# A cast moved from ScalarE to VectorE, two buffers unshared and two groups of loads re-placed, in a two-layer transformer kernel

## The chip, the cores and the metric

The kernel runs on one core of one Trainium2 chip. The metric is the device time of one launch in microseconds. A core has five engines that run their own instruction streams and meet at semaphores: PE (TensorE, matrix products), VectorE (DVE), ScalarE (ACT), POOL (GpSimd) and SP (SyncE), which here issues every DMA.

## The reference

The input is x, 32 sequences of 256 tokens with 128 channels, f32. Four stages follow each other, each with a residual and a layer norm:

```python
x = _layernorm(x + _L0_attn_ref(x, ...))  # 16 heads of 8; softmax(q k / sqrt(8) - slope_h |i - j|) v; out projection
x = _layernorm(x + _L0_ffn_ref(x, ...))   # 8 experts, top 2 of softmax; silu(x w1) * (x w3) @ w2; plus a shared expert
x = _layernorm(x + _L1_attn_ref(x, ...))  # 44 fixed offsets: softmax of q[n] . k[n - off] + bias, sum of v[n - off]; sigmoid gate; out projection
x = _layernorm(x + _L1_ffn_ref(x, ...))   # 8 experts, top 2 of logits; one linear map each
```

## The kernel before

One sequence (256 tokens) is one unit of work, and the work on a sequence is cut into stages that run in different passes of one software pipeline. In pass t, stage s works on sequence t - LAG[s]. A1 (q, k, v of the first attention) has lag 0, S (scores, for the row maxima) and M lag 1, A2 (scores again, exponent, product with v) and A3 lag 2, B (first experts) 3, C1 (offset attention: scores and weights) 4, C2 (its product with v) 5, D (second experts) 6, D2 7. So a pass in the middle of the run works on eight sequences. There are 39 passes. A1 runs in passes 0 to 31 and C2 in passes 5 to 36.

Inside a pass each engine has its own order of steps, written out by hand in the table ORDER; all waits are on semaphores with counts, so an engine stands still where its next step's inputs are late, whatever else it could do.

The scores need q and k in more than bf16's precision. So q and k (tile qk, f32, 128x512) are split in three bf16 parts in the tile parts: hi on ScalarE (L674 to L677), then rest = qk - hi on VectorE in place (L919), then mid = bf16(rest) (the cast, step A1.mid, on ScalarE at L681, between the exponents A2.exp.10 and A2.exp.11), then lo = rest - mid on VectorE (L930). Each part goes to DRAM (d_parts, step A1.part, L331) and comes back spread over 96 partitions in the tile stack (step A1.rows, L338 and L343). In the next pass, PE multiplies stacks into scores, one head at a time: S.s.k writes one of two PSUM banks, VectorE's S.max.k (L1027) takes row maxima out of it, and S.s.k+2 waits for S.max.k.

C1 and C2 share buffers. POOL's C1.prod (L1098, eight a pass) writes products of q and shifted k into prod; PE sums them (C1.sc, L581); the softmax weights go through DRAM (d_w) and come back by DMA as wb (steps C1.wb and C2.wb, L368), on top of prod; VectorE multiplies wb by shifted v in place (C2.pv, L939); POOL adds halves in two additions C2.add.0 and C2.add.1 (L1090); PE adds the rest up (C2.sm, L463). There are two such tiles, prod[0] and prod[1], for even and odd sequences.

POOL starts its first addition of a pass when VectorE's products C2.pv.0 to C2.pv.3 are done. On VectorE these stand ahead of A1.v (L924), S.max.6 and S.max.7, and then the gate ranking G.rank (L867 to L883) and, later, G.weigh (L893 to L905).

SP loads constants in four groups: a first group, the score tables, the group consts (19 loads, semaphore ld_const) behind the last DMA of pass 0, and the expert weights (three loads, ld_expert) behind the last DMA of pass 1. PE waits for ld_const in M.mT of pass 1, its last step there.

Of the kernel before, what the change touches and what calls it, by code (L numbers as in the profile page):

```python
# [55 lines left out]
    "act": """  # L56
        A1.qk  A2.exp.0 A2.exp.1 A2.exp.2 A2.exp.3 A2.exp.4 A2.exp.5 A2.exp.6 A3n.nm C2n.nm A2.exp.7 B.xT
        A2.exp.8 A2.exp.9 D.xT B2.nm A2.exp.10 A1.mid A2.exp.11 C1.xT A2.exp.12 G.ge D2.nm A2.exp.13 C1.qk A2.exp.14
        A2.exp.15 B.cT B.ab.0 B.ab.1 C1.vg A3.cp B.ab.2 B.ab.3 B.ab.4 C1.sc B.ab.5 B.ab.6 C1.exp B.ab.7 A3.aT B.ab.8
        C1.wT M.mT""",  # L60
    "dve": """
        S.max.0 S.max.1 B2.res D2.mom S.max.2 N.root.0 S.max.3 N.root.1 N.root.2 S.max.4 N.root.3 S.max.5 A1.rest
        C2.pv.0 C2.pv.1 C2.pv.2 C2.pv.3 A1.v S.max.6 S.max.7 G.rank C2.pv.4 A1.lo C2.pv.5 C2.pv.6 C2.pv.7 G.weigh
        D.acc.0 S.max.8 D.acc.1 C2.gt S.max.9 S.max.10 B.wu.0 B.wu.1 S.max.11 D.acc.2 B.wu.2 C2.res S.max.12
        S.max.13 A3.rec B.wu.3 A3.num S.max.14 B.wu.4 C1.mx B.wu.5 S.max.15 B.wu.6 C1.sum A3.res B.wu.7 B.wu.8
# [38 lines left out]
def network(nc, A, out):  # L104
# [4 lines left out]
    with ctx:  # L109
# [77 lines left out]
        scs = wT  # L187
        wb = prod
        pv = wb
# [30 lines left out]
        actA1 = steps("actA1", "q k hi*2")  # L220
        actMid = steps("actMid", "mid")
        actM = steps("actM", "mT")
# [6 lines left out]
        actG = steps("actG", "ge")  # L229
        dveA1, dveS = steps("dveA1", "rest v lo"), steps("dveS", "max*16")  # L230
        dveA3 = steps("dveA3", "rec num*2 " + LN)
# [67 lines left out]
        def _(sp):  # L299
# [12 lines left out]
            def one(t):  # L312
                r = stages(t)
                for what, n in ORDER["sp"]:
                    if what == "X.xT" and (e := r["X"]) is not None:
                        sp.wait_ge(peA1.sem, peA1.count(e - 1, "v"))
                        sp.dma_start(xT[:], A["xT"][:, e * T:e * T + T]).then_inc(ld_xT, 16)
# [4 lines left out]
                    if what == "A1.part" and (e := r["A1"]) is not None:  # L322

                        if n == 0:
                            sp.wait_ge(ld_stack, dma_count(e - 1, N_STACK))
                            sp.wait_ge(actA1.sem, actA1.count(e, "hi", 1))
                        elif n == 1:
                            sp.wait_ge(actMid.sem, actMid.count(e, "mid"))
                        else:
                            sp.wait_ge(dveA1.sem, dveA1.count(e, "lo"))  # L330
                        sp.dma_start(d_parts[:, n].rearrange("s p n -> p s n"), parts[:, :, n, :]).then_inc(st_part[n], 16)  # L331
# [30 lines left out]
                    for half, st in enumerate(("C1", "C2")):  # L362
                        if what == st + ".wb" and (e := r[st]) is not None:

                            if half == 0:
                                sp.wait_ge(st_w, dma_count(e))
                                sp.wait_ge(peC1.sem, peC1.count(e, "sc"))
                            sp.dma_start(wb[e % 2][:, 8 * half:8 * half + 8, :].rearrange("p s n -> p (s n)"),  # L368
                                         bass.AP(d_w.tensor, 8 * half * T,
                                                 [[NS * T, H], [0, HD], [1, 8 * T]])).then_inc(ld_w[half], 16)  # L370
                    if what == "M.m" and (e := r["M"]) is not None:
                        sp.wait_ge(actM.sem, actM.count(e, "mT"))
                        sp.dma_start(stack[e % 3][ROW_M:ROW_M + 1, 0], mT[:]).then_inc(ld_m, 16)
                    if what == "D2.out" and (e := r["D2"]) is not None:
                        sp.wait_ge(actND.sem, actND.count(e, "nm", 1))
                        sp.dma_start(out_rows[:, e * TT:e * TT + TT, :], xout[:]).then_inc(st_out, 16)
                if t == 1:
                    for dst, name in expert_consts:
                        sp.dma_start(dst[:], A[name]).then_inc(ld_expert, 16)
                if t == 0:  # L380
                    for dst, name in consts:
                        sp.dma_start(dst[:], A[name]).then_inc(ld_const, 16)
                    sp.dma_start(identb[:].bitcast(U16), A["identb"]).then_inc(ld_const, 16)
                    for tt in range(TT):
                        for dst, name in ((bo0, "bo0"), (boc, "boc")):
                            sp.dma_start(dst[:, tt, :],
                                         bass.AP(A[name].tensor, 0, [[0, 128], [1, 128]])).then_inc(ld_const, 16)

# [5 lines left out]
        def _(pe):  # L394
# [12 lines left out]
            def one(t):  # L407
                r = stages(t)
                if t == 1:
                    pe.wait_ge(setup_dve, 12)  # L410
                if t == LAG["C1"]:
                    pe.wait_ge(setup_dve, SETUP_DVE)
                    pe.wait_ge(setup_act, SETUP_ACT)
                for what, n in ORDER["pe"]:
# [42 lines left out]
                    if what == "C2.sm" and (e := r["C2"]) is not None:  # L457
                        take(turn_bank("sm", 0), ("C2", dveC2, "gt", 0), t)
                        o = bTU[turn_bank("sm", 0)]
                        for p in range(2):  # L460
                            pe.wait_ge(poolC2.sem, poolC2.count(e, "add", p))
                            for x in range(4):
                                i = mm(o[:, 0:T], ident[:], pv[e % 2][:, 8 * p + x, :], start=(p == 0 and x == 0),  # L463
                                       stop=(p == 1 and x == 3))
# [109 lines left out]
                    if what == "C1.sc" and (e := r["C1"]) is not None:  # L574
# [3 lines left out]
                        for s in range(2):  # L578
                            for o2 in range(2):
                                for j in range(4):  # L580
                                    i = mm(b7[32 * j:32 * j + 32, s * T:s * T + T], hsum[:, o2, :],  # L581
                                           prod[e % 2][:, 2 * (4 * s + j) + o2, :], start=(s == 0 and o2 == 0), stop=o2 == 1,
                                           skip_group_check=True)
# [56 lines left out]
        def _(act):  # L640
# [142 lines left out]
        def _(dve):  # L783
# [125 lines left out]
            def one(t):  # L909
# [5 lines left out]
                for what, n in ORDER["dve"]:  # L915
# [4 lines left out]
                    if what == "A1.v" and (e := r["A1"]) is not None:  # L920
# [4 lines left out]
                                        bv0[:].rearrange("p t c -> p (t c)").rearrange("p (a r d) -> p a r d", r=2, d=HD),  # L925
                                        ALU.add).then_inc(dveA1.done("v"), 1)
                    if what == "A1.lo" and (e := r["A1"]) is not None:
                        dve.wait_ge(st_part[2], dma_count(e - 1))
                        dve.wait_ge(actMid.sem, actMid.count(e, "mid"))
                        v.tensor_tensor(parts[:, :, 2, :], rest[:], parts[:, :, 1, :],  # L930
                                        ALU.subtract).then_inc(dveA1.done("lo"), 1)
                    if what == "C2.pv" and (e := r["C2"]) is not None:
# [4 lines left out]
                        if n == 0:  # L937
                            dve.wait_ge(actC1.sem, actC1.count(e, "v"))
                        v.tensor_tensor(pv[e % 2][:, 2 * p:2 * p + 2, :], wb[e % 2][:, 2 * p:2 * p + 2, :], shifted(vC, p),  # L939
                                        ALU.mult).then_inc(dveC2.done("pv", n), 1)  # L940
# [132 lines left out]
        def _(pool):  # L1073
# [3 lines left out]
            def one(t):  # L1077
# [3 lines left out]
                for what, n in ORDER["pool"]:  # L1081
# [5 lines left out]
                    if what == "C2.add" and (e := r["C2"]) is not None:  # L1087

                        pool.wait_ge(dveC2.sem, dveC2.count(e, "pv", 4 * n + 3))
                        tt_(pv[e % 2][:, 8 * n:8 * n + 4, :], pv[e % 2][:, 8 * n:8 * n + 4, :], pv[e % 2][:, 8 * n + 4:8 * n + 8, :],  # L1090
                            ALU.add).then_inc(poolC2.done("add", n), 1)
                    if what == "C1.prod" and (e := r["C1"]) is not None:

                        if n == 0:
                            pool.wait_ge(actC1.sem, actC1.count(e, "k"))
                            pool.wait_ge(dveC2.sem, dveC2.count(e - 2, "gt"))
                        p = n
                        tt_(prod[e % 2][:, 2 * p:2 * p + 2, :], shifted(kC, p), qC[:].unsqueeze(1).to_broadcast([128, 2, T]),  # L1098
                            ALU.mult).then_inc(poolC1.done("prod", p), 1)
# [119 lines left out]
```

## Time and profile before

| what | value |
|---|---|
| time, median of 3 runs | 1566.44 us (1564.01 to 1566.7) |
| the profiled execution's own time | 1564.01 us |
| its span, from first to last instruction | 1562.2 us |
| mean granted TensorE clock | 0.975 of full speed |
| PE busy | 1472.7 us, 94% |
| VectorE busy | 1239.5 us, 79% |
| ScalarE busy | 933.9 us, 60% |
| POOL busy | 685.3 us, 44% |
| DMA engines, mean over the span | 115 GB/s |

The busy times are of one execution, and an engine counts as busy while an instruction of it is in flight, also when that instruction is being held up. Times inside the kernel are counted from the start of the span. Line numbers (L930) are those of the kernel before.

### The profile page before, as it was taken

What the parts mean: (1) busy time and instruction counts of PE and PEld (TensorE: products, weight loads), DVE (VectorE), ACT (ScalarE), POOL (GpSimd) and SP (SyncE); (2) the same over time, 40 slices, a digit from 0 to 9 for tenths busy, and PEclk for the clock granted to TensorE, in tenths of its full rate; (3) what the DMA queues carried; (4) which work ended last, traced back from release to release, by engine and by line L of the source; (5) the groups of instructions that cost most, each with busy time, mean ns of one, the idle gap of its engine ahead of it and who ended that gap; (6) DMA issues with size and microseconds to landing.
All of it is one profiled execution on the core that took longest, in us unless ns stands there. A gap on an engine that the chain in (4) does not pass through costs nothing.

```text
span 1562.2 us, 35071 instructions
## 1 busy us (share of the span) xinstructions
PE 1472.7 (94%) x12384; PEld 1171.0 (75%) x12384; DVE 1239.5 (79%) x3646; ACT 933.9 (60%) x1868; POOL 685.3 (44%) x644
## 2 busy tenths in 40 slices
PE   4899999999999999999999999999999999998855
PEld 2677788778778787788788778878887788776633
DVE  4567788888888888888888888888888888776656
ACT  1666756666666566666766666666566676654411
POOL 0024455554434455543445554334455543455531
PEclk9999999999999999999999999999999999999867
DMA  4324443344444334444443344344334434433321
GB/s 145 127 86 136 134 128 108 113 134 109 113 136 126 125 101 129 140 103 115 129 135 106 112 139 122 99 136 126 119 107 130 139 100 116 126 92 82 83 51 46
DMA packets 83563, 179.75 MB, mean 115 GB/s; under 512 B 9771, under 2 KB 65835, under 8 KB 66219
## 3 DMA queue, kind: packets, MB, share of 16 engines
q1 hardware_dynamic: 83390, 177.52, 39.9%
q8 instruction: 99, 1.62, 0.4%
q14 instruction: 74, 0.61, 0.1%
HBM read 151.80 MB, written 25.43 MB: 113 GB/s over the span
## 4 chain that ended last, share of the span: by engine, by line
PE 82%; DVE 8%; DMA 3%; issue 3%; POOL 2%; SPq 1%; ACT 1%; DVEq 0%; POOLq 0%; ACTq 0%
PE bTU L572 8%; PE bPV L543 8%; PE bPV L521 8%; PE bTU L573 8%; PE bS L560 7%; PE bTU L490 7%; PE bTU L463 6%; PE bTU L505 6%; PE b L581 4%; PE bS L563 3%; PE bTU L507 3%; PE b L454 2%; DVE mneg L1027 2%; PE b L437 1%; POOL prod L1098 1%
## 5 line engine op out<-in xcount | busy, mean ns | idle before, releaser
L1027 DVE TENSOR_REDUCE mneg<-bS 128x2 bf16<-128x512 f32 x512 | 339.6, 687 | 64.9 <-PE bS L563 63.4
L1090 POOL TENSOR_TENSOR prod<-prod 128x1024 f32<-128x1024 f32 x64 | 150.6, 2353 | 473.1 <-DVE prod L939 473.1
L1098 POOL TENSOR_TENSOR prod<-kC,qC 128x512 f32<-128x512 f32 x256 | 307.8, 1243 | 13.6 <-issue 13.6
L721 ACT ACTIVATE P<-bTU 128x512 f32<-128x512 f32 x512 | 287.7, 596 | 31.3 <-PE bTU L507 24.8
L1110 POOL TENSOR_TENSOR h<-ub,gBcb 128x256 f32<-128x256 f32 x256 | 183.8, 730 | 276.0 <-DVE ub L1040 264.7
L560 PE MATMUL bS<-stack 96*128 96x256 bf16 x1024 | 225.5, 279 | 15.9 <-DVE mneg L1027 7.8
L731 ACT ACTIVATE sil<-bTU,b 128x256 f32<-128x256 f32 x288 | 136.6, 475 | 155.5 <-PE bTU L573 148.3
L505 PE MATMUL bTU<-stack 97*128 97x256 bf16 x1024 | 215.2, 275 | 1.4 <-DMA stack<-mT 0.5
L563 PE MATMUL bS<-dist,identh 128*128 128x128 f16 x1024 | 200.1, 222 | 0.0
L507 PE MATMUL bTU<-dist,identh 128*128 128x128 f16 x1024 | 193.5, 220 | 0.0
L572 PE MATMUL bTU<-x1T,w 128*128 128x256 f32 x576 | 178.7, 392 | 1.1 <-DVE ub L1040 1.0
L573 PE MATMUL bTU<-x1T,w 128*128 128x256 f32 x576 | 171.3, 379 | 0.0
L939 DVE TENSOR_TENSOR prod<-prod,vC 128x512 f32<-128x512 f32 x256 | 161.5, 683 | 12.2 <-DMA prod<-d_w 12.2
L560 PEld LDWEIGHTS bS<-stack 96*128 96x128 bf16 x1024 | 101.4, 99 | 72.3 <-DVE mneg L1027 27.0
L505 PEld LDWEIGHTS bTU<-stack 97*128 97x128 bf16 x1024 | 102.9, 101 | 57.1 <-ACT P L721 27.0
L543 PE MATMUL bPV<-w,h 128*128 128x128 f32 x1152 | 142.4, 277 | 1.9 <-POOL h L1110 1.9
L490 PE MATMUL bTU<-ew,x3T 128*128 128x256 f32 x512 | 142.4, 405 | 0.4 <-DVE nDy L977 0.4
L543 PEld LDWEIGHTS bPV<-w,h 128*128 128x128 f32 x1152 | 134.5, 192 | 3.7 <-POOL h L1110 3.0
L521 PE MATMUL bPV<-P,Vz 128*32 128x256 f32 x2048 | 137.0, 385 | 0.2 <-ACT P L721 0.2
L977 DVE SCALAR_TENSOR_TENSOR nDy<-bTU,gc,nDy 128x128 f32<-128x128 f32 x448 | 126.1, 342 | 12.6 <-PE bTU L490 12.6
L1040 DVE SCALAR_TENSOR_TENSOR ub<-bTU,b,sil 128x256 f32<-128x256 f32 x256 | 116.9, 468 | 13.5 <-POOL h L1110 11.1
L463 PE MATMUL bTU<-prod,ident 128*128 128x256 f32 x512 | 118.4, 384 | 5.0 <-POOL prod L1090 5.0
(156 smaller groups left out, 2634.0 us busy)
## 6 DMA issues: line engine op xcount, KB each, us to landing
prod<-d_w SPq DMA_DIRECT2D x64, 1024.0 KB, 9.5
stack<-d_parts SPq DMA_DIRECT2D x192, 192.0 KB
gBcb<-d_cB SPq DMA_DIRECT2D x32, 1024.0 KB, 5.5
d_parts<-parts SPq DMA_DIRECT2D x96, 128.0 KB, 2.0
d_w<-wT SPq DMA_DIRECT2D x32, 256.0 KB, 2.1
xT<-in_xT SPq DMA_DIRECT2D x32, 128.0 KB, 2.3
x<-in_x SPq DMA_DIRECT2D x32, 128.0 KB, 2.2
out_x<-xout SPq DMA_DIRECT2D x32, 128.0 KB, 1.9
```

The lines of the kernel that those rows point to most:

```text
L490: i = mm(o[:, tt * T:tt * T + T], x3T[:, tt * 128:tt * 128 + 128], ew[:, 2 * n:2 * n + 2, :].rearrange("p x c -> p (x c)"), start=True, st ...
L505: mm(o[:, q], stack[e % 3][0:ROW_M + 1, 1, h, kt * 128:kt * 128 + 128], stack[e % 3][0:ROW_M + 1, 0, h, :], start=True, stop=False)
L507: i = mm(o[:, c], identh[:], dist[:], start=False, stop=True)
L521: i = mm(bPV[32 * j:32 * j + 32, half * T:half * T + T], Vz[e % 3][:, kt, 4 * j + rr, :], P[(4 * rr + j) % 8][:, kt, :], start=(rr == 0 an ...
L543: i = mm(bPV[:, tt * 128:tt * 128 + 128], h9[:, x, tt * 128:tt * 128 + 128], w2[:, expert(x), :], start=False, stop=(x == E), skip_group_c ...
L560: mm(o[:, qt * T:qt * T + T], stack[e % 3][0:ROW_M, 0, h, qt * 128:qt * 128 + 128], stack[e % 3][0:ROW_M, 1, h, :], start=True, stop=False)
L563: i = mm(o[:, c], identh[:], dist[:], start=False, stop=True)
L572: mm(bAB[:, 0:T], w13[:, x, 0, :], x1T[:], start=True, stop=True)
L573: mm(bAB[:, T:2 * T], w13[:, x, 1, :], x1T[:], start=True, stop=True).then_inc(peB.done("ab", n), 1)
L721: act_f(P[k % 8][:].rearrange("p a b -> p (a b)"), bTU[turn_bank("ST", k)][:], ACT.Exp, scale=SLOPES[head(k)]).then_inc(actA2.done("exp", ...
L1027: v.tensor_reduce(mneg[:, :, k], bS[k % 2][:].rearrange("p (a b) -> p a b", a=TT), op=ALU.max, axis=AX.X, negate=True).then_inc(dveS.done( ...
L1098: tt_(prod[e % 2][:, 2 * p:2 * p + 2, :], shifted(kC, p), qC[:].unsqueeze(1).to_broadcast([128, 2, T]), ALU.mult).then_inc(poolC1.done("pr ...
```

## The change

The diff makes four edits. The cast A1.mid goes from ScalarE to VectorE, right behind A1.v and ahead of S.max.6, as a tensor_copy of the same tiles; its semaphore count goes into VectorE's A1 steps. The pair of tiles prod[0] and prod[1], each used for products and weights in turn, becomes one tile prod for the products and one tile wb for the weights, with the waits that go with it. The expert loads go to the head of pass 1 on SP, and the constant loads are written behind the step A1.rows.2 of pass 0. PE's wait for the constants goes from M.mT of pass 1 to the head of pass 1.

```diff
     "act": """
-        A1.qk  A2.exp.0 ... A2.exp.9 D.xT B2.nm A2.exp.10 A1.mid A2.exp.11 C1.xT ...
+        A1.qk A2.exp.0 ... A2.exp.9 D.xT B2.nm A2.exp.10 A2.exp.11 C1.xT ...
     "dve": """
-        C2.pv.0 C2.pv.1 C2.pv.2 C2.pv.3 A1.v S.max.6 S.max.7 G.rank C2.pv.4 A1.lo C2.pv.5 C2.pv.6 C2.pv.7 G.weigh
+        C2.pv.0 C2.pv.1 C2.pv.2 C2.pv.3 A1.v A1.mid S.max.6 S.max.7 G.rank C2.pv.4 A1.lo C2.pv.5 C2.pv.6 C2.pv.7
...
-        prod = [sb(f"prod{i}", [128, NS, T]) for i in range(2)]
+        prod = sb("prod", [128, NS, T])
-        wb = prod
+        wb = sb("wb", [128, NS, T])
         pv = wb
...
@@ sync
                 for what, n in ORDER["sp"]:
+                    if t == 1 and (what, n) == ORDER["sp"][0]:
+                        for dst, name in expert_consts:
+                            sp.dma_start(dst[:], A[name]).then_inc(ld_expert, 16)
...
                             if half == 0:
                                 sp.wait_ge(st_w, dma_count(e))
-                                sp.wait_ge(peC1.sem, peC1.count(e, "sc"))
-                            sp.dma_start(wb[e % 2][:, 8 * half:8 * half + 8, :].rearrange("p s n -> p (s n)"),
+                                sp.wait_ge(dveC2.sem, dveC2.count(e - 1, "gt"))
+                            sp.dma_start(wb[:, 8 * half:8 * half + 8, :].rearrange("p s n -> p (s n)"),
...
+                    if t == 0 and (what, n) == ("A1.rows", 2):
+                        for dst, name in consts:
+                            sp.dma_start(dst[:], A[name]).then_inc(ld_const, 16)
...
-                if t == 1:
-                    for dst, name in expert_consts:
-                        sp.dma_start(dst[:], A[name]).then_inc(ld_expert, 16)
-                if t == 0:
-                    for dst, name in consts:
-                        sp.dma_start(dst[:], A[name]).then_inc(ld_const, 16)
...
@@ tensor
                 if t == 1:
+                    pe.wait_ge(ld_const, 16 * N_CONST)
                     pe.wait_ge(setup_dve, 12)
...
                         pe.wait_ge(dveS.sem, dveS.count(e, "max", 15))
-                        if e == 0:
-                            pe.wait_ge(ld_const, 16 * N_CONST)
@@ scalar
-                    if what == "A1.mid" and (e := r["A1"]) is not None:
-                        act.wait_ge(st_part[1], dma_count(e - 1))
-                        act.wait_ge(dveA1.sem, dveA1.count(e, "rest"))
-                        nc.scalar.copy(parts[:, :, 1, :], rest[:]).then_inc(actMid.done("mid"), 1)
@@ vector
+                    if what == "A1.mid" and (e := r["A1"]) is not None:
+                        dve.wait_ge(st_part[1], dma_count(e - 1))
+                        dve.wait_ge(dveA1.sem, dveA1.count(e, "rest"))
+                        v.tensor_copy(parts[:, :, 1, :], rest[:]).then_inc(dveA1.done("mid"), 1)
                     if what == "A1.lo" and (e := r["A1"]) is not None:
                         dve.wait_ge(st_part[2], dma_count(e - 1))
-                        dve.wait_ge(actMid.sem, actMid.count(e, "mid"))
+                        dve.wait_ge(dveA1.sem, dveA1.count(e, "mid"))
...
@@ gpsimd
                             pool.wait_ge(actC1.sem, actC1.count(e, "k"))
-                            pool.wait_ge(dveC2.sem, dveC2.count(e - 2, "gt"))
+                            pool.wait_ge(peC1.sem, peC1.count(e - 1, "sc"))
```

The other lines of the diff only drop the index e % 2 where prod, wb and pv are used, and move "mid" in the lists of steps.

## Rows read from the trace of the kernel before

**Rows 1.** The page: shares of the chain by engine; one costly group.

```profile
PE 82%; DVE 8%; DMA 3%; issue 3%; POOL 2%; SPq 1%; ACT 1%; DVEq 0%; POOLq 0%; ACTq 0%
...
L1027 DVE TENSOR_REDUCE mneg<-bS 128x2 bf16<-128x512 f32 x512 | 339.6, 687 | 64.9 <-PE bS L563 63.4
```

**Rows 2.** Timeline of VectorE, 700 to 748 us: start, duration, engine, line, operation.

```profile
723.73 0.69 DVE L1027 TENSOR_REDUCE mneg<-bS 128x2 bf16<-128x512 f32 x1
...
729.88 0.42 DVE L924 TENSOR_TENSOR Vz<-b,bv 128x256 f32<-128x256 f32 x1
730.22 1.28 DVE L1027 TENSOR_REDUCE mneg<-bS 128x2 bf16<-128x512 f32 x2
732.00 0.19 DVE L867 COPY gL<-b 128x32 f32<-128x32 f32 x1 [0.50 <-issue]
...
737.02 0.18 DVE L899 RECIPROCAL grec<-gsum 128x4 f32<-128x4 f32 x1
737.23 1.91 DVE L905 TENSOR_TENSOR gc<-gw,grec 128x32 f32<-128x32 f32 x1
```

**Rows 3.** Timeline of POOL, 655 to 790 us.

```profile
730.04 2.35 POOL L1090 TENSOR_TENSOR prod<-prod 128x1024 f32<-128x1024 f32 x1 [10.22 <-DVE prod L939]
736.74 2.35 POOL L1090 TENSOR_TENSOR prod<-prod 128x1024 f32<-128x1024 f32 x1 [4.34 <-DVE prod L939]
```

**Rows 4.** Timeline of PE, 716 to 764 us.

```profile
724.47 0.28 PE L560 MATMUL bS<-stack 96*128 96x256 bf16 x1
...
731.76 0.41 PE L437 MATMUL b<-ident,x 128*128 128x128 f32 x2
732.01 0.27 PE L560 MATMUL bS<-stack 96*128 96x256 bf16 x1
...
738.49 3.62 PE L463 MATMUL bTU<-prod,ident 128*128 128x256 f32 x16
```

**Rows 5.** Timeline of ScalarE, 700 to 748 us.

```profile
731.15 0.63 ACT L681 CAST parts<-qk 128x512 bf16<-128x512 f32 x1
...
732.21 0.37 ACT L688 COPY x2T<-b 128x256 f32<-128x256 f32 x1
```

**Rows 6.** Line 930 alone: count, duration in ns (least, median, most), starts, shapes.

```profile
L930 DVE TENSOR_TENSOR parts<-qk,parts x32: 679/684/693, 13.5 to 1320.3; 128x512 bf16<-128x512 f32 x32
```

**Rows 7.** Timeline of all engines, two other stretches.

```profile
776.04 2.36 POOL L1090 TENSOR_TENSOR prod<-prod 128x1024 f32<-128x1024 f32 x1 [11.14 <-DVE prod L939]
777.73 0.96 DVE L875 TENSOR_TENSOR gdf<-gL 128x256 f32<-128x256 f32 x1
...
1487.53 2.34 POOL L1090 TENSOR_TENSOR prod<-prod 128x1024 f32<-128x1024 f32 x1 [11.47 <-DVE prod L939]
1487.65 2.37 DVE L875 TENSOR_TENSOR gdf<-gL 128x128 f32<-128x128 f32 x1
```

**Rows 8.** Timeline of all engines, 0 to 76 us; SPq is SP's issue of a DMA.

```profile
17.04 1.19 PE L419 MATMUL b<-xT,wqk 128*128 128x256 f32 x2 [6.12 <-DMA xT<-in_xT]
...
18.02 1.06 PE L420 MATMUL b<-xT,wqk 128*128 128x256 f32 x2
...
24.06 0.37 PE L560 MATMUL bS<-stack 96*128 96x256 bf16 x1 [4.98 <-issue]
...
27.97 0.43 SPq L386 DMA_DIRECT2D boc<-in_boc  x1
...
54.51 0.69 DVE L930 TENSOR_TENSOR parts<-qk,parts 128x512 bf16<-128x512 f32 x1 [1.27 <-ACT parts L681]
...
66.90 0.28 PE L560 MATMUL bS<-stack 96*128 96x256 bf16 x1 [1.21 <-DMA stack<-d_parts]
```

**Rows 9.** The tile boc, the last of the constants: its two loads' landing.

```profile
DMA to landing us min/median/max: 2.9/3.7/4.4
```

**Rows 10.** DMA issues: the last expert load, its size and time from issue to landing.

```profile
ew<-in_ew SPq DMA_DIRECT2D x1, 512.0 KB, 9.6
```

**Rows 11.** Waits of SP's queue: total us, times, longest.

```profile
SPq L368 <- DMA d_w<-wT: 17.9, 32, 2.2
```

More of the change, by code:

```diff
@@ L56 @@
     "act": """
[L57 to L60, printed above, removed]
+        A1.qk A2.exp.0 A2.exp.1 A2.exp.2 A2.exp.3 A2.exp.4 A2.exp.5 A2.exp.6 A3n.nm C2n.nm A2.exp.7 B.xT A2.exp.8
+        A2.exp.9 D.xT B2.nm A2.exp.10 A2.exp.11 C1.xT A2.exp.12 G.ge D2.nm A2.exp.13 C1.qk A2.exp.14 A2.exp.15 B.cT
+        B.ab.0 B.ab.1 C1.vg A3.cp B.ab.2 B.ab.3 B.ab.4 C1.sc B.ab.5 B.ab.6 C1.exp B.ab.7 A3.aT B.ab.8 C1.wT M.mT""",
     "dve": """
         S.max.0 S.max.1 B2.res D2.mom S.max.2 N.root.0 S.max.3 N.root.1 N.root.2 S.max.4 N.root.3 S.max.5 A1.rest
-        C2.pv.0 C2.pv.1 C2.pv.2 C2.pv.3 A1.v S.max.6 S.max.7 G.rank C2.pv.4 A1.lo C2.pv.5 C2.pv.6 C2.pv.7 G.weigh
-        D.acc.0 S.max.8 D.acc.1 C2.gt S.max.9 S.max.10 B.wu.0 B.wu.1 S.max.11 D.acc.2 B.wu.2 C2.res S.max.12
+        C2.pv.0 C2.pv.1 C2.pv.2 C2.pv.3 A1.v A1.mid S.max.6 S.max.7 G.rank C2.pv.4 A1.lo C2.pv.5 C2.pv.6 C2.pv.7
+        G.weigh D.acc.0 S.max.8 D.acc.1 C2.gt S.max.9 S.max.10 B.wu.0 B.wu.1 S.max.11 D.acc.2 B.wu.2 C2.res S.max.12
         S.max.13 A3.rec B.wu.3 A3.num S.max.14 B.wu.4 C1.mx B.wu.5 S.max.15 B.wu.6 C1.sum A3.res B.wu.7 B.wu.8
@@ L220, in network @@
         actA1 = steps("actA1", "q k hi*2")
-        actMid = steps("actMid", "mid")
         actM = steps("actM", "mT")
@@ L229, in network @@
         actG = steps("actG", "ge")
-        dveA1, dveS = steps("dveA1", "rest v lo"), steps("dveS", "max*16")
+        dveA1, dveS = steps("dveA1", "rest v mid lo"), steps("dveS", "max*16")
         dveA3 = steps("dveA3", "rec num*2 " + LN)
@@ L326, in one @@
                             sp.wait_ge(actA1.sem, actA1.count(e, "hi", 1))
-                        elif n == 1:
-                            sp.wait_ge(actMid.sem, actMid.count(e, "mid"))
                         else:
-                            sp.wait_ge(dveA1.sem, dveA1.count(e, "lo"))
+                            sp.wait_ge(dveA1.sem, dveA1.count(e, ("mid", "lo")[n - 1]))
                         sp.dma_start(d_parts[:, n].rearrange("s p n -> p s n"), parts[:, :, n, :]).then_inc(st_part[n], 16)
@@ L366, in one @@
                                 sp.wait_ge(st_w, dma_count(e))
-                                sp.wait_ge(peC1.sem, peC1.count(e, "sc"))
-                            sp.dma_start(wb[e % 2][:, 8 * half:8 * half + 8, :].rearrange("p s n -> p (s n)"),
+                                sp.wait_ge(dveC2.sem, dveC2.count(e - 1, "gt"))
+                            sp.dma_start(wb[:, 8 * half:8 * half + 8, :].rearrange("p s n -> p (s n)"),
                                          bass.AP(d_w.tensor, 8 * half * T,
                                                  [[NS * T, H], [0, HD], [1, 8 * T]])).then_inc(ld_w[half], 16)
+                    if t == 0 and (what, n) == ("A1.rows", 2):
+                        for dst, name in consts:
+                            sp.dma_start(dst[:], A[name]).then_inc(ld_const, 16)
+                        sp.dma_start(identb[:].bitcast(U16), A["identb"]).then_inc(ld_const, 16)
+                        for tt in range(TT):
+                            for dst, name in ((bo0, "bo0"), (boc, "boc")):
+                                sp.dma_start(dst[:, tt, :],
+                                             bass.AP(A[name].tensor, 0, [[0, 128], [1, 128]])).then_inc(ld_const, 16)
                     if what == "M.m" and (e := r["M"]) is not None:
@@ L376, in one @@
                         sp.dma_start(out_rows[:, e * TT:e * TT + TT, :], xout[:]).then_inc(st_out, 16)
-                if t == 1:
-                    for dst, name in expert_consts:
-                        sp.dma_start(dst[:], A[name]).then_inc(ld_expert, 16)
-                if t == 0:
-                    for dst, name in consts:
-                        sp.dma_start(dst[:], A[name]).then_inc(ld_const, 16)
[L383 to L387, printed above, removed]
             passes(one)
@@ L462, in one @@
                             for x in range(4):
-                                i = mm(o[:, 0:T], ident[:], pv[e % 2][:, 8 * p + x, :], start=(p == 0 and x == 0),
+                                i = mm(o[:, 0:T], ident[:], pv[:, 8 * p + x, :], start=(p == 0 and x == 0),
                                        stop=(p == 1 and x == 3))
@@ L581, in one @@
                                     i = mm(b7[32 * j:32 * j + 32, s * T:s * T + T], hsum[:, o2, :],
-                                           prod[e % 2][:, 2 * (4 * s + j) + o2, :], start=(s == 0 and o2 == 0), stop=o2 == 1,
+                                           prod[:, 2 * (4 * s + j) + o2, :], start=(s == 0 and o2 == 0), stop=o2 == 1,
                                            skip_group_check=True)
@@ L938, in one @@
                             dve.wait_ge(actC1.sem, actC1.count(e, "v"))
-                        v.tensor_tensor(pv[e % 2][:, 2 * p:2 * p + 2, :], wb[e % 2][:, 2 * p:2 * p + 2, :], shifted(vC, p),
+                        v.tensor_tensor(pv[:, 2 * p:2 * p + 2, :], wb[:, 2 * p:2 * p + 2, :], shifted(vC, p),
                                         ALU.mult).then_inc(dveC2.done("pv", n), 1)
@@ L1089, in one @@
                         pool.wait_ge(dveC2.sem, dveC2.count(e, "pv", 4 * n + 3))
-                        tt_(pv[e % 2][:, 8 * n:8 * n + 4, :], pv[e % 2][:, 8 * n:8 * n + 4, :], pv[e % 2][:, 8 * n + 4:8 * n + 8, :],
+                        tt_(pv[:, 8 * n:8 * n + 4, :], pv[:, 8 * n:8 * n + 4, :], pv[:, 8 * n + 4:8 * n + 8, :],
                             ALU.add).then_inc(poolC2.done("add", n), 1)
@@ L1095, in one @@
                             pool.wait_ge(actC1.sem, actC1.count(e, "k"))
-                            pool.wait_ge(dveC2.sem, dveC2.count(e - 2, "gt"))
+                            pool.wait_ge(peC1.sem, peC1.count(e - 1, "sc"))
                         p = n
-                        tt_(prod[e % 2][:, 2 * p:2 * p + 2, :], shifted(kC, p), qC[:].unsqueeze(1).to_broadcast([128, 2, T]),
+                        tt_(prod[:, 2 * p:2 * p + 2, :], shifted(kC, p), qC[:].unsqueeze(1).to_broadcast([128, 2, T]),
                             ALU.mult).then_inc(poolC1.done("prod", p), 1)
```

## Prediction

> **What bounds the kernel now.** First the chain that ended last [rows 1]: 82% of it is PE, 8% VectorE, 3% DMA. So what does not make PE wait costs nothing, and each edit is asked where PE meets it. Then one steady pass, the one whose attention norms start near 718 us, engine by engine. On VectorE [rows 2] the reader is to see the place of the moved copy: right behind the V addition that starts at 729.88 and ahead of the pair of score maxima (S.max.6 and S.max.7) that starts at 730.22. On POOL [rows 3] the first C2 addition starts at 730.04, 0.18 us before that place, and lasts 2.35 us. On PE [rows 4] S.s.8, which needs S.max.6, starts at 732.01, straight behind C1's transposes. The pair of maxima takes 1.28 us, one alone 0.69 [rows 1, 2], so S.max.6 is done at 730.91, and S.s.8 has 1.1 us to spare. Last, the start of the program, where PE waits for loads and nothing else hides an edit.
>
> **The cast that changes engines.** ScalarE loses 32 casts of 0.63 us [rows 5]. Does PE get this back? In the pass shown the cast starts at 731.15 and the copy of x2T, which PE's C1.qk needs, at 732.21 [rows 5], 0.04 us after the two transposes it reads (731.76 plus 0.41) [rows 4]. So ScalarE was waiting for PE there, and I take a gain of 0; the dear end would be the cast's 0.5 us of ScalarE in each of 32 passes, 16 us.
>
> VectorE gains a copy 128x512, f32 to bf16, SBUF to SBUF. No row shows one. The nearest by tile and shape is the subtraction on the same tiles at 0.68 us [rows 6]; 0.3 us if two elements go at a time, 0.6 us if one. Alone that is less than the 1.1 us which S.s.8 can spare: price 0. But it starts 0.18 us behind POOL's addition, and VectorE beside a POOL addition is not always free. The multiplication with two SBUF operands of 32 elements (L905) starts at 737.23 and takes 1.91 us: it ends at 739.14, when POOL's second addition (736.74 plus 2.35) has ended [rows 2, 3]. The subtraction L875 does the same in two more places: over 1487.65 to 1490.02 with the addition at 1487.53 to 1489.87, and over 777.73 to 778.69 with the addition at 776.04 to 778.40 [rows 7]. It ends 0.15 us behind the addition with 128 elements and 0.29 us with 256, that is, it streams only when POOL lets go. The reciprocal at 737.02, one operand, goes through under the same addition in 0.18 us [rows 2].
>
> So is the copy of the held kind or of the passing kind? It has one operand, like the reciprocal; in tiles, shape and output it is nearest to the subtraction of two operands [rows 6]. The trace alone leaves it open, and both ends stay in the range. I take held, at 3 in 4, since a copy is the one operation that could fetch one operand as two streams.
>
> The Trainium skill, page "SBUF — State Buffer", section "SBUF: two separate sides", says that VectorE and GpSimd share a port pair under an exclusive lock, taken for a whole instruction by a GpSimd operation or by a VectorE operation with two SBUF inputs or in a two-port mode; the page "VectorE: DVE Perf Modes", section "The perf-mode tier table", puts an fp32 tensor_copy in SBUF in such a mode. By these the copy is held; the rows on L905 and L875 agree for two operands, and no row before shows the copy. By the pages the sum below comes to 1611, by the reciprocal's row to 1575.
>
> Held, the copy waits from 730.22 until 732.39 and then streams 0.29 us (two elements at a time, as 256 at L875) or 0.58 us: it ends at 732.68 or 732.97. The next VectorE instruction starts 0.08 us before the end of one (730.22, with the V addition ending at 730.30), so S.max.6 runs from 732.60 to 733.29. PE follows 0.05 us behind a maximum it waits for (one ends at 724.42, PE starts at 724.47), so S.s.8 starts at 733.34 in place of 732.01 [rows 2, 4]: 1.33 us a pass, 1.62 at the dear end. I take 1.33.
>
> What is late next: gate ranking (L867) goes from 732.00 to 733.8, 1.8 later, and so do the products behind it and POOL's second addition (it ends at 740.9). PE, itself 1.33 late, starts the eight sums of C2.sm at 739.82 and needs the second addition half-way through their 3.62 us, at 741.6 [rows 2 to 4]. There is room, so the slip does not grow. It repeats in each pass that has both a copy (passes 0 to 31) and a C2 addition (from pass 5): 27 passes, 27 x 1.33 = 35.9 us. PE is in no other wait there that could take it up.
>
> **The wait for constants.** PE now waits for all 19 constant loads ahead of pass 1, where before it did so at that pass's last step. The last one is issued at 27.97 and these land 2.9 to 4.4 us after issue, 3.7 in the middle [rows 8, 9]: 31.7. Queued behind the wait are A1.qk (17.04 to 19.08, 2.04 us) and S.s.0, which ran at 24.06 [rows 8]. Now A1.qk starts at 31.7 and S.s.0 at 33.7: 9.7 us late (8.9 to 10.4). All of pass 1 is behind it, and the stacks that pass 2 reads are built from it, so nothing hides it. In pass 1 the copy on VectorE adds some 0.4 us ahead of the third part. In pass 2 there is a gain: VectorE sat idle 1.27 us for the cast before its subtraction at 54.51, and this led to PE's wait of 1.21 us for the stack at 66.90 [rows 8]; the copy stands earlier on VectorE, so I take back 1.2. The sum for the start is 9.7 + 0.4 - 1.2 = 8.9 us, with 7 and 10.5 as ends.
>
> **The rest.** The three expert loads go from behind pass 1's last DMA to ahead of its first on SP's queue. They take some 0.43 us of issue each, like the load at 27.97 [rows 8], and land up to 9.6 us after issue [rows 10], so by 40. Queued behind them on SP are the stores and loads of the parts for pass 2; the first of these parts is ready only 4 us after PE's late A1.qk begins, at 35.7, and the rows load waits for the third, ready past 42. Price 0; without that cover, up to 5 us. They are first needed by PE in pass 3. The constant loads are issued at the same point of pass 0 as before: nothing stands between the two places in that pass. The separate buffers: SP's load of wb waits for a C2 step of the same pass in place of C1.sc; what ended that wait before was the store of the weights [rows 11], at the pass's end, later than either. POOL's products wait for C1.sc of the pass before, long done. Price 0.
>
> **Sum.** The profiled execution took 1564.01 us with a span of 1562.2. 1564.0 + 35.9 + 8.9 = 1608.8. The median of the runs shown is 2.4 us above that execution, which gives 1611.
>
> **Rivals.**
> Not held: the copy runs in 0.3 to 0.6 us like the reciprocal, S.max.6 ends at 731.5 at the latest, S.s.8 is not touched. Only the start is paid: 1566.4 + 8.9 = 1575. For it: one operand. Against it: shape and tiles.
> Held, and the slip grows: ranking is 1.8 us late while PE is 1.33 late; if a step between them (ScalarE's exponent of the gates, queued ahead of exp.13) has no room, PE loses the other 0.5 as well, 27 x 0.5 = 13: 1624. Against it: the room worked out above.
> The wait at the start is covered: constants land sooner, or pass 2's waits take the delay up. Then 1566.4 + 35.9 = 1602. Against it: pass 2 begins with a wait for stacks built out of pass 1.
> Faster: ScalarE's half microsecond per pass reaches PE, 16 us, and the copy is not held: 1566.4 + 8.9 - 16 = 1559. It decides if PE waits for ScalarE behind exp.10 for more than 8.9 / 32 = 0.28 us a pass; x2T's 0.04 us speaks against it.
>
> **How the numbers follow.** Held as priced 0.62, not held 0.20, slip grows 0.08, start covered 0.05, faster 0.05. The predicted time is the first, 1611, whose own range is 1604 to 1621 (start 7 to 10.5, copy 1.33 to 1.62). The range must reach to the case of the passing copy to leave out no more than 2 in 10: from 1573 to 1621. A change of 0.2%, 3 us, is about what a measurement of this kernel tells from none. Faster comes from the last rival alone, 0.05; same from a mix of it with less at the start, 0.02; slower 0.93.
>
> **What would show it.** In the changed profile the copy should last some 2.5 us from pass 5 on and end 0.3 us behind POOL's addition, and 0.3 to 0.7 us in passes 0 to 4; S.s.8 should start straight behind S.max.6, with PE waiting over 1 us, and a pass should take 1.3 us more. If the copy is short beside the addition, the first rival holds. At the start A1.qk of pass 1 should begin near 32 us and S.s.0 near 34. The prediction is wrong if PE's wait for S.max.6 stays absent, or if passes lengthen with a copy that is not held.

## The result and the profile after

The changed kernel takes 1642.1 us (median of 4 runs, 1639.1 to 1646.1); the kernel before takes 1566.6 us beside it. The ratio is 1.0487 [1.0456, 1.0516]: 4.9% slower. The direction was the one predicted, the size was not: 75.6 us were lost where 44.6 were forecast, and 1642 lies outside the range of 1573 to 1621. The profiled execution took 1645.5 us with a span of 1643.7, which is 81.5 us over that of before, and its mean granted TensorE clock is 0.952, where it was 0.975.

The page of the changed kernel first: the shares of the chain, the granted clock in 40 slices, and two groups, the second of them PE's score products with the idle time ahead of them. L1022 is the maxima line, L557 the first line of the score products.

```profile
PEclk9899999999999999999999999999999999999866
...
PE 78%; DVE 12%; DMA 4%; issue 2%; SPq 1%; ACT 1%; POOL 1%; POOLq 0%; DVEq 0%; ACTq 0%
...
L1022 DVE TENSOR_REDUCE mneg<-bS 128x2 bf16<-128x512 f32 x512 | 339.4, 686 | 74.4 <-PE bS L560 72.8
...
L557 PE MATMUL bS<-stack 96*128 96x256 bf16 x1024 | 227.0, 280 | 43.0 <-DVE mneg L1022 41.4
```

VectorE's share of the chain has grown from 8% to 12% [rows 1]. The last row says where: PE stood 41.4 us ahead of its score products, waiting for VectorE's maxima, where it stood 7.8 in the kernel before:

```profile
L560 PE MATMUL bS<-stack 96*128 96x256 bf16 x1024 | 225.5, 279 | 15.9 <-DVE mneg L1027 7.8
```

The 40 slices hide the rest, since a slice of 41 us rounds a dip of 3 us away.

Now the moved copy, as the tile parts shows it: duration in ns (least, median, most), first and last start, shapes.

```profile
L921 DVE CAST parts<-qk x32: 414/2462/2469, 13.1 to 1392.3; 128x512 bf16<-128x512 f32 x32
```

There are two durations: 0.41 us in the passes without a C2 addition, 2.46 us in those with one. The timeline around one of them, VectorE and POOL:

```profile
771.05 0.42 DVE L915 TENSOR_TENSOR Vz<-b,bv 128x256 f32<-128x256 f32 x1
...
771.21 2.36 POOL L1085 TENSOR_TENSOR wb<-wb 128x1024 f32<-128x1024 f32 x1 [10.22 <-DVE wb L934]
...
771.38 2.47 DVE L921 CAST parts<-qk 128x512 bf16<-128x512 f32 x1
...
773.77 1.28 DVE L1022 TENSOR_REDUCE mneg<-bS 128x2 bf16<-128x512 f32 x2
```

The copy starts 0.17 us behind the addition and ends at 773.85, 0.28 us behind the addition's end at 773.57. The maxima that stood right behind the V addition [rows 2] now follow the copy. This is the hold as it was priced.

PE's timeline in an earlier pass of the run, and then in the pass just shown (in brackets the idle time and what ended it):

```profile
585.81 0.28 PE L557 MATMUL bS<-stack 96*128 96x256 bf16 x1 [1.16 <-DVE mneg L1022]
...
586.50 0.65 PE L440 MATMUL b<-x2T,wc 128*128 128x256 f32 x2
586.99 0.59 PE L441 MATMUL b<-x2T,wc 128*128 128x256 f32 x2
587.51 1.07 PE L518 MATMUL bPV<-P,Vz 128*32 128x256 f32 x16
...
774.51 0.28 PE L557 MATMUL bS<-stack 96*128 96x256 bf16 x1 [1.17 <-DVE mneg L1022]
...
774.70 0.41 PE L557 MATMUL bS<-stack 96*128 96x256 bf16 x1
...
775.64 1.17 PE L440 MATMUL b<-x2T,wc 128*128 128x256 f32 x2
776.60 1.06 PE L441 MATMUL b<-x2T,wc 128*128 128x256 f32 x2
777.59 1.30 PE L518 MATMUL bPV<-P,Vz 128*32 128x256 f32 x16
```

In both passes S.s.8 no longer stands straight behind the transposes [rows 4]: PE waits 1.16 to 1.17 us for S.max.6. Behind the wait the two passes part. At 585.81 the products run on as before. At 774.51 the first product still takes 0.28 us, the next one of its kind 0.41, and C1.qk 1.17 and 1.06 us in place of 0.65 and 0.59. From S.s.8 to the start of the product P V it is 1.70 us (585.81 to 587.51) in the first pass and 3.08 (774.51 to 777.59) in the second, and there that product itself takes 0.23 longer: 1.61 us in all. The windows of the same stretches (start:end, length, then busy time of PE, PEld, DVE, ACT, POOL with counts, granted clock, DMA share, GB/s) say why:

```profile
771.30:774.50 3.20, 2.05 (x22) 1.65 (x18) 3.20 (x4) 2.51 (x6) 2.27 (x1) 1.00 0.15 36
774.50:777.60 3.10, 3.08 (x13) 2.06 (x14) 3.03 (x9) 1.48 (x4) 0.00 (x0) 0.53 0.00 0
777.60:780.00 2.40, 2.40 (x28) 1.56 (x28) 2.33 (x7) 1.47 (x4) 0.30 (x1) 0.90 0.75 206
...
582.60:585.80 3.20, 2.05 (x22) 1.65 (x18) 3.20 (x4) 2.50 (x6) 2.26 (x1) 1.00 0.05 13
585.80:588.60 2.80, 2.79 (x29) 1.78 (x30) 2.73 (x9) 1.47 (x5) 0.00 (x0) 1.00 0.00 0
```

TensorE's granted clock is full until the wait and falls to its lower level behind it, 1.2 of 2.4 GHz, until about 778: 0.53 on average over 3.1 us and 0.90 over the next 2.4. That is 3.1 x 0.47 + 2.4 x 0.10 = 1.7 us of lost clock. In the other pass it stays at 1.00.

What this makes of a pass is read from POOL's first additions: two consecutive ones with the clock up between them, and one that stands a pass ahead of the addition at 771.21 above.

```profile
582.51 2.35 POOL L1085 TENSOR_TENSOR wb<-wb 128x1024 f32<-128x1024 f32 x1 [10.22 <-DVE wb L934]
...
628.88 2.36 POOL L1085 TENSOR_TENSOR wb<-wb 128x1024 f32<-128x1024 f32 x1 [10.22 <-DVE wb L934]
...
723.23 2.36 POOL L1085 TENSOR_TENSOR wb<-wb 128x1024 f32<-128x1024 f32 x1 [10.21 <-DVE wb L934]
```

From 582.51 to 628.88 it is 46.37 us, from 723.23 to 771.21 it is 47.98, where a steady pass of before takes 45.09. The 27 intervals that begin with a held copy take 69.5 us more than the same intervals of before: 6 of them 1.28 us each (7.7), and 21 of them 2.94 on average (61.8). The 21 are those behind whose wait the granted clock fell.

The start last: PE's first product of pass 1 and SP's loads ahead of it.

```profile
28.22 0.43 SPq L376 DMA_DIRECT2D boc<-in_boc  x1
28.69 0.91 SPq L315 DMA_DIRECT2D w<-in_w  x2
29.64 0.67 SPq L315 DMA_DIRECT2D ew<-in_ew  x1
...
33.63 1.22 PE L416 MATMUL b<-xT,wqk 128*128 128x256 f32 x2 [22.60 <-DMA boc<-in_boc]
```

PE now waits for the last constant, and A1.qk goes from 17.04 [rows 8] to 33.63. The first C2 addition of the run stands at 156.17 where it stood at 146.81: the start costs 9.4 us in this pair of profiles. (One profile's start can be several us off: e8 below, whose median time is within 1 us of the kernel before's, has this addition at 153.81. The medians of e2, e3 and e5 put the start at 7.3 to 9.0 us.) With the passes' 69.5 this is 78.9 of the span's 81.5; the other 2.6 us lie in the emptying pipeline at the end.

### The profile page after: what moved, and what is told of

It reads as the page before. It is cut to its first block, busy times and chain, and to the rows that moved or that the text cites. A ratio compares the mean times of both kernels' runs of the same rounds, so it can differ in the third digit from the quotient of the medians.

```text
span 1643.7 us, 35072 instructions
## 1 busy us (share of the span) xinstructions
PE 1509.9 (92%) x12384; PEld 1187.4 (72%) x12384; DVE 1301.8 (79%) x3678; ACT 922.9 (56%) x1836; POOL 685.1 (42%) x644
## 4 chain that ended last, share of the span: by engine, by line
PE 78%; DVE 12%; DMA 4%; issue 2%; SPq 1%; ACT 1%; POOL 1%; POOLq 0%; DVEq 0%; ACTq 0%
PE bTU L569 8%; PE bPV L518 8%; PE bTU L570 7%; PE bPV L540 7%; PE bS L557 7%; PE bTU L487 7%; PE bTU L460 7%; PE bTU L502 5%; DVE parts L921 4%; PE b L578 4%; PE bS L560 3%; PE bTU L504 3%; DVE mneg L1022 2%; DMA stack<-mT 2%; PE b L440 2%
## 5 line engine op out<-in xcount | busy, mean ns | idle before, releaser
L1022 DVE TENSOR_REDUCE mneg<-bS 128x2 bf16<-128x512 f32 x512 | 339.4, 686 | 74.4 <-PE bS L560 72.8
L1085 POOL TENSOR_TENSOR wb<-wb 128x1024 f32<-128x1024 f32 x64 | 150.5, 2351 | 520.3 <-DVE wb L934 520.3
L712 ACT ACTIVATE P<-bTU 128x512 f32<-128x512 f32 x512 | 283.5, 595 | 49.0 <-PE bTU L504 45.3
L557 PE MATMUL bS<-stack 96*128 96x256 bf16 x1024 | 227.0, 280 | 43.0 <-DVE mneg L1022 41.4
L502 PE MATMUL bTU<-stack 97*128 97x256 bf16 x1024 | 219.3, 279 | 1.8 <-DMA stack<-mT 0.9
L504 PE MATMUL bTU<-dist,identh 128*128 128x128 f16 x1024 | 197.3, 223 | 0.0
L557 PEld LDWEIGHTS bS<-stack 96*128 96x128 bf16 x1024 | 101.5, 99 | 104.5 <-DVE mneg L1022 67.6
L934 DVE TENSOR_TENSOR wb<-wb,vC 128x512 f32<-128x512 f32 x256 | 161.5, 683 | 12.4 <-DMA wb<-d_w 12.4
L518 PE MATMUL bPV<-P,Vz 128*32 128x256 f32 x2048 | 146.0, 406 | 0.2 <-ACT P L712 0.2
L460 PE MATMUL bTU<-wb,ident 128*128 128x256 f32 x512 | 118.8, 385 | 5.9 <-POOL wb L1085 5.9
```

Source lines behind the costliest of these rows:

```text
L502: mm(o[:, q], stack[e % 3][0:ROW_M + 1, 1, h, kt * 128:kt * 128 + 128], stack[e % 3][0:ROW_M + 1, 0, h, :], start=True, stop=False)
L504: i = mm(o[:, c], identh[:], dist[:], start=False, stop=True)
L518: i = mm(bPV[32 * j:32 * j + 32, half * T:half * T + T], Vz[e % 3][:, kt, 4 * j + rr, :], P[(4 * rr + j) % 8][:, kt, :], start=(rr == 0 an ...
L557: mm(o[:, qt * T:qt * T + T], stack[e % 3][0:ROW_M, 0, h, qt * 128:qt * 128 + 128], stack[e % 3][0:ROW_M, 1, h, :], start=True, stop=False)
L712: act_f(P[k % 8][:].rearrange("p a b -> p (a b)"), bTU[turn_bank("ST", k)][:], ACT.Exp, scale=SLOPES[head(k)]).then_inc(actA2.done("exp", ...
L1022: v.tensor_reduce(mneg[:, :, k], bS[k % 2][:].rearrange("p (a b) -> p a b", a=TT), op=ALU.max, axis=AX.X, negate=True).then_inc(dveS.done( ...
```

## The experiments

Three questions: is it the copy, and is it held by POOL's addition; where does a pass lose 2.9 us when the hold explains 1.3; and what does the start cost. Each run is compared with the kernel before, run on the same chip (1570.1, 1568.5 and 1567.5 us in the three groups of runs).

**e1: the copy alone.** The kernel before with the cast moved to VectorE; buffers, loads and PE's wait as before.

```diff
+                        v.tensor_copy(parts[:, :, 1, :], rest[:]).then_inc(dveA1.done("mid"), 1)
-                        nc.scalar.copy(parts[:, :, 1, :], rest[:]).then_inc(actMid.done("mid"), 1)
```

> The kernel before with the copy on VectorE behind A1.v and nothing else of the change. Clock theory (POOL's addition holds the copy, PE waits 1.2 us for S.max.6, and behind this wait TensorE's granted clock is at its lower level for some 3 us in most passes): the passes of the changed kernel, 48.0 or 46.4 us in place of 45.1, without its late start: 1630 to 1635 us, granted clock near 0.95. Rival (the separate buffers or the early expert loads bring the part of the loss that the prediction lacks, some 30 us): about 1602, the predicted 1.3 us a pass alone.

Measured: 1631.2 us, 1.0401 [1.0374, 1.0428], clock 0.954. The copy is held in the same way:

```profile
L923 DVE CAST parts<-qk x32: 415/2463/2473, 13.2 to 1378.8; 128x512 bf16<-128x512 f32 x32
```

Of the 27 passes with a held copy 9 lose about 1.3 us and 18 about 2.9. The cast alone makes 61 of the 75.6 us.

**e2: all but the copy.** The changed kernel with the cast back on ScalarE.

```diff
-                        v.tensor_copy(parts[:, :, 1, :], rest[:]).then_inc(dveA1.done("mid"), 1)
+                        nc.scalar.copy(parts[:, :, 1, :], rest[:]).then_inc(actMid.done("mid"), 1)
```

> The changed kernel with the cast back on ScalarE between A2.exp.10 and A2.exp.11; buffers, loads and PE's early wait stay. Clock theory: passes of 45.1 us and the late start alone, 9 to 11 us: 1576, granted clock as before, near 0.975. Rival (buffers and loads share in the loss): 1590 or more, with passes above 45.1 us.

Measured: 1578.2 us, 1.0052 [1.0037, 1.0067]; passes back at 45.1 us. Buffers and loads cost nothing in a pass; what is left is the start.

**e3: the same copy as one stream.** The changed kernel with the copy written as a maximum over an axis of length 1, which gives the same values.

```diff
-                        v.tensor_copy(parts[:, :, 1, :], rest[:]).then_inc(dveA1.done("mid"), 1)
+                        v.tensor_reduce(parts[:, :, 1, :], rest[:].unsqueeze(3), op=ALU.max, axis=AX.X).then_inc(dveA1.done("mid"), 1)
```

> The changed kernel with the same copy at the same place written as a tensor_reduce over an axis of one element, which reads its operand as one stream. Theory of the hold: it passes beside POOL's addition in 0.6 to 0.7 us, S.s.8 does not wait, the clock stays: 1576, the late start alone. Rival (any further work of VectorE ahead of S.max.6 costs this much): 1600 to 1640. If the hold falls on any operation that writes 512 elements into SBUF: as the changed kernel, 1642.

Measured: 1577.4 us, 1.0048 [1.0032, 1.0065], clock 0.976, passes 45.1. The reduction's durations over all 32 passes, and then the timeline of one of them with the addition beside it:

```profile
L921 DVE TENSOR_REDUCE parts<-qk x32: 674/676/681, 13.3 to 1328.6; 128x512 bf16<-128x512 f32 x32
```

```profile
606.86 2.36 POOL L1085 TENSOR_TENSOR wb<-wb 128x1024 f32<-128x1024 f32 x1 [10.23 <-DVE wb L934]
...
607.04 0.68 DVE L921 TENSOR_REDUCE parts<-qk 128x512 bf16<-128x512 f32 x1
```

At the same place, 0.18 us behind the addition's start, the reduction goes through in 0.68 us. So neither the place nor the extra work on VectorE costs anything; the kind of operation does. Alone the reduction is slower than the copy (0.68 against 0.41 us), beside POOL it is 1.8 us faster. The Trainium skill, page "VectorE: DVE Perf Modes", section "The perf-mode tier table", lists tensor_reduce as having only the plain mode and an fp32 copy in SBUF as having a doubled one; with the lock that the prediction took from the Trainium skill's page on SBUF, this tells the two operations apart as these runs do.

**e4: PE kept busy in the wait.** The changed kernel, with four small products ahead of S.s.8 in passes 6 to 31 that add zeros to a sum that is open at that point, so that they work where PE would stand.

```diff
+                        if k == 8 and r["C2"] is not None and r["A1"] is not None and r["D"] is not None:
+                            for _ in range(4):
+                                mm(bPV[:, 0:PAD], ident[:], kC[:, 0:PAD], start=False, stop=False, skip_group_check=True)
```

> The changed kernel with four products with a block of zeros (128x192, f32, added into bPV, which changes nothing) on PE ahead of S.s.8 in passes 6 to 31, 0.33 us each at the higher clock: PE is busy while it would wait for S.max.6. The work is added, no wait is taken away. Clock theory: the clock does not fall, passes of 46.4 to 46.6 us: 1608 to 1616. Rival (the slip of VectorE and ScalarE grows to 2.9 us a pass, and the clock is beside the point): 1642 or more, since PE only gets work added.

Measured: 1617.3 us, 1.0305 [1.0287, 1.0323], clock 0.973. PE's timeline in one pass, and a window over most of the run (columns as above):

```profile
761.95 1.47 PE L552 MATMUL bPV<-kC,ident 128*128 128x192 f32 x8
763.28 0.28 PE L560 MATMUL bS<-stack 96*128 96x256 bf16 x1
...
763.97 0.65 PE L440 MATMUL b<-x2T,wc 128*128 128x256 f32 x2
764.46 0.59 PE L441 MATMUL b<-x2T,wc 128*128 128x256 f32 x2
```

```profile
200.00:1300.00 1100.00, 1091.23 (x9323) 880.26 (x9321) 947.78 (x2635) 669.07 (x1341) 509.79 (x476) 1.00 0.42 117
```

The copy is still held (2.465 us in the middle), S.s.8 is as late as before, and yet the run is 25 us faster than the changed kernel with more work on PE: C1.qk is back at 0.65 and 0.59 us, most passes take 46.37, and the granted clock does not fall in any of the 27; the few longer passes (up to 48.39 us) lost their time with the clock up. This separates the two parts of the loss: the hold costs 1.3 us a pass, the clock behind it the other 1.6.

**e5: PE's wait for the constants alone**, in the kernel before.

```diff
                 if t == 1:
+                    pe.wait_ge(ld_const, 16 * N_CONST)
                     pe.wait_ge(setup_dve, 12)
-                        if e == 0:
-                            pe.wait_ge(ld_const, 16 * N_CONST)
```

> The kernel before with PE's wait for the constants at the head of pass 1 and nothing else of the change. Theory of the start: this wait is the whole of the 0.5% that is left when the cast is back on ScalarE: plus 7 to 9 us, 1577 against 1570. Rival (the early expert loads or the separate buffers make the late start): no more than 2 us, 1572.

Measured: 1577.5 us, 1.0059 [1.0045, 1.0072], passes 45.1. The 9.0 us over the kernel before are all that e2 costs too.

```profile
31.78 1.22 PE L420 MATMUL b<-xT,wqk 128*128 128x256 f32 x2 [20.77 <-DMA boc<-in_boc]
```

**e6: the expert loads back behind pass 1**, in the changed kernel (one run).

```diff
-                    if t == 1 and (what, n) == ORDER["sp"][0]:
-                        for dst, name in expert_consts:
-                            sp.dma_start(dst[:], A[name]).then_inc(ld_expert, 16)
+                if t == 1:
+                    for dst, name in expert_consts:
+                        sp.dma_start(dst[:], A[name]).then_inc(ld_expert, 16)
```

> The changed kernel with the three expert loads behind the last DMA of pass 1 again. In the changed kernel the constants landed at 33.6 us, 1.9 later than predicted. If the expert loads that follow them on the queue slow them, A1.qk of pass 1 starts near 32.4 here; if not, again at 33.6. Time within 2 us of the changed kernel's in both cases.

Measured: 1638.6 us, clock 0.956. A1.qk of pass 1 starts at 32.02, near the 31.78 of e5; in the four kernels with early expert loads it starts at 33.63 (the changed kernel), 34.34 (e2), 34.11 (e3) and 34.02 (e4). The last constant lands 5.4 us behind its issue in the changed kernel (5.4 to 5.6 in the four), 3.9 here and 3.7 in e5. So the expert loads do slow the constants, by some 1.5 to 2 us. Whether the whole run feels it is not shown: e2 with the early loads is no slower against its kernel before (8.1 us) than e5 without them (9.0). In the profiles about half of the delay is taken up early: A1.qk of pass 1 is 2.6 us later in e2 than in e5, but S.s.0 of pass 2 only 1.4 (54.66 and 53.29), as PE waits less for its stack there (1.45 and 3.30 us). The 3.5 us by which e6 lies below the changed kernel are less than what three passes more or fewer at the lower clock make (here 18 lost it, there 21).

**e7: the wait without the hold.** The kernel before, cast on ScalarE, with four chained writes of an unused tile on VectorE ahead of S.max.6 in passes 5 to 31.

```diff
+                        if k == 6 and r["C2"] is not None and r["A1"] is not None:
+                            for _ in range(4):
+                                dve.wait_ge(idled, 4 * (t - 5) + _)
+                                v.memset(idle[:], 0.0).then_inc(idled, 1)
```

> The kernel before, cast on ScalarE, with four writes of a constant (128x512 f32, some 0.5 us each) on VectorE ahead of S.max.6 in passes 5 to 31: work that is added, with no POOL in it, and delays S.max.6 by some 2.1 to 2.4 us. Clock theory: what counts is that PE waits some 1.2 us at S.s.8, whoever makes it: passes of 46.3 to 48 us, granted clock near 0.955, 1625 to 1635. Rival (the clock falls only beside an operation that POOL holds): passes of 46.4 at most and clock 0.975: 1600 to 1606.

Measured: 1637.8 us, 1.0439 [1.0423, 1.0454], clock 0.943 in the profiled run. PE there:

```profile
771.84 0.28 PE L562 MATMUL bS<-stack 96*128 96x256 bf16 x1 [1.24 <-DVE mneg L1033]
...
772.78 1.17 PE L445 MATMUL b<-x2T,wc 128*128 128x256 f32 x2
773.74 1.06 PE L446 MATMUL b<-x2T,wc 128*128 128x256 f32 x2
```

Passes take 46.45 or 48.05 us, some longer. No operation is held here (each write takes 0.48 us), and the same wait of PE is followed by the same slow products. The clock's loss belongs to PE's wait, whoever makes it.

**e8 and e9: other places for the cast.** The kernel before with the cast on VectorE, in e8 right behind A1.rest, ahead of the products that release POOL's addition; in e9 behind S.max.7, where it is still beside the addition but no longer ahead of S.max.6.

```diff
-S.max.5 A1.rest C2.pv.0 C2.pv.1 C2.pv.2 C2.pv.3 A1.v S.max.6 S.max.7 G.rank
+S.max.5 A1.rest A1.mid C2.pv.0 C2.pv.1 C2.pv.2 C2.pv.3 A1.v S.max.6 S.max.7 G.rank
...
+S.max.5 A1.rest C2.pv.0 C2.pv.1 C2.pv.2 C2.pv.3 A1.v S.max.6 S.max.7 A1.mid G.rank
```

> The kernel before with the cast on VectorE, but right behind A1.rest and ahead of C2.pv.0, when POOL has nothing to do. Theory of the hold: the copy takes 0.41 to 0.43 us in all passes, S.s.8 keeps some 0.7 us to spare, passes stay at 45.1; the start gains the 1.2 us that VectorE waited for ScalarE in pass 2: 1568 to 1570 against 1570. Rival (0.35 us more on VectorE in each pass reaches PE elsewhere, with or without a fall of the clock): 1580 or more.

> The kernel before with the cast on VectorE behind S.max.7 and ahead of the gate ranking: still under POOL's first addition, so held for 1.2 us or so, but no longer ahead of the maximum that PE waits for. Clock theory: the hold makes the ranking some 0.7 us late, which has room; PE does not wait, the clock stays: 1570, the same as before. Rival (the slip through ranking, the exponent of the gates and ScalarE's queue reaches PE and makes the missing part of the loss): passes above 45.1 us, 1580 or more.

Measured: e8 1569.5 us, 1.0007 [0.9997, 1.0017]; e9 1569.4 us, 1.0015 [1.0004, 1.0026]; most passes 45.1 in both. In e8 the copy is short in every pass; in e9 it is held for what is left of the addition (first fence e8, its line alone; second fence e9, its timeline):

```profile
L923 DVE CAST parts<-qk x32: 426/427/430, 13.3 to 1320.8; 128x512 bf16<-128x512 f32 x32
```

```profile
596.62 1.27 DVE L923 CAST parts<-qk 128x512 bf16<-128x512 f32 x1
...
597.22 0.27 PE L557 MATMUL bS<-stack 96*128 96x256 bf16 x1
```

S.s.8 at 597.22 is untouched in e9: 1.97 us behind the start of the addition, as before. Ranking is 0.6 us late there (2.55 us behind that start, 1.96 before), and the run is no more than 0.15% [0.04, 0.26] longer. So a held operation costs much here only where PE waits behind it. The 1.2 us that e8 was to gain at the start do not show in its time. Neither place makes the kernel faster than before; no version that beats it came out of the runs.

## Why the prediction missed

**The cast on ScalarE gives nothing back: right.** e2 and e3 differ in the engine of the cast and by 0.8 us in 1578.

**The copy is held: right.** It was put at 3 in 4, to end 0.29 us behind the addition; it ends 0.28 behind, with 512 elements in that time, which is the rate of two at a time that was taken. The rows on L905 and L875 [rows 2, 7] gave the price of an operation that the trace did not show. The first rival (not held, 1575) falls; e3 is what it would have looked like, at 1577.

**S.s.8 is late by 1.33 us: right.** A pass whose clock stays takes 1.28 us more.

**The sum over the passes: wrong.** "27 x 1.33 = 35.9 us" was the step that failed: the term was 69.5. It took the slip of PE's start for the whole price of the wait, as if PE's work behind it kept its length. In 21 of 27 passes TensorE's granted clock fell behind the wait and the next few products took up to 1.8 times as long, 1.6 us more a pass. The stretch was only looked at for room, not for what a wait does to the engine that waits; every term was worked out at the full clock. With 27 passes at 1.28 the profiled execution would have taken 1564.0 + 9.4 + 34.6 + 2.6 = 1610.6 us; e4, where the clock stays up in all 27, took 1617, with 5.6 us in passes that were longer for another reason. The prediction's upper end had no case with the clock in it.

The Trainium skill, page "TensorE: Matmul & The Clock Gate", section "HAM oscillation — how this bites in real kernels", tells of a kernel in which a wait that comes back in each step of its loop lowers the clock each time, so that the work behind it starts slow. The trace agrees in kind, in 21 passes of 27. The Trainium skill puts the waits of that kernel, for DMA, at some 3 to 5 us. Here 1.2 us was enough.

Why 6 passes with the same wait (1.16 against 1.17 us) kept the clock was not settled by these runs. They do not lie scattered: they are passes 13 to 15 and 21 to 23 (in e1 the same and 29 to 31). Ahead of the second three, in passes 16 to 20, the clock falls 0.57, 0.37, 0.18 and 0.00 us behind the start of S.s.8 and then 0.16 us ahead of it, and in the next three not at all. So it seems to matter when the wait comes and not how long it is; what sets the moments of the fall stays open.

**The slip does not grow: right as it was meant, and beside the point.** Ranking is 1.8 us late, as worked out (774.97, 3.76 us behind the start of the addition, where it was 1.96), and a pass whose clock stays up is 1.28 us longer and no more. e9, where ranking alone is late, by 0.6 us, costs 0.15%. The second rival gave 1624 for a further loss of 0.5 us a pass; a larger one came, by another way.

**The wait for constants: right in size, partly by luck.** 8.9 us were priced, 9.4 are seen in the profile and 9.0 in e5. But A1.qk itself is 1.9 us later than the 31.7 worked out, 1.6 of it because the expert loads, put at 0, slow the landing of the constants (e6 starts at 32.02). S.s.0 of pass 1 is 11.4 us late (35.50 in place of 24.06), not 9.7. Pass 2's S.s.0 is 10.7 late (53.42 in place of 42.70): 0.7 came back where the sum added 0.4, and why was not tested. Pass 3's is 9.65 late (76.55 in place of 66.90), since PE's wait of 1.21 us for the stack is gone, as was priced. The third rival (start covered, 1602) falls.

**Buffers and re-placed loads at 0: right in the passes** (e2 at 45.1 us each). The rival "faster" falls with e2 and e3.

**The range of the first case.** Its low end of 1604 does not come out of the ends named for it: 1566.4 + 35.9 + 7 is 1609. The miss does not hang on it.

## What to carry to other kernels

A wait on TensorE's path costs its own length and then what the clock takes behind it: before summing "passes times slip", ask what the clock does if the engine stands there in every pass, and look for the products that would then run at half speed. When an operation moves to VectorE, its place beside POOL's work matters more than its duration: a copy of 0.41 us became one of 2.46, while a slower one-stream form of it took 0.68 and cost nothing. Of two late operations on the same engine only the one with PE behind it needs to be priced.

## What the runs showed of the hardware

- A VectorE copy f32 to bf16 of 128x512 from SBUF to SBUF is held by a POOL addition for as long as that lasts (2.46 us against 0.41), like operations of two SBUF operands; a reduction with one operand of the same size is not (0.68 us). The profile counts a held instruction as busy and names no releaser: only its duration beside others of its line shows it.
- A wait of about 1.2 us on TensorE, in a stretch that is otherwise busy, was followed by the lower clock in 21 of 27 passes, for some 3 us; in e7 plain writes of a constant on VectorE made the same wait (1.24 us), with the same fall. Products that add zeros, put into the wait, kept the clock up and made the run 25 us faster with no earlier data.
- The three expert loads, queued behind the small broadcast loads on the same queue, moved the landing of the last of these from 3.7 and 3.9 us behind its issue (e5, e6) to 5.4 to 5.6 (four kernels, one profile each).
